# Half of a symmetrising addition moved from VectorE and GpSimd to a ScalarE copy and an accumulating transfer

## What was changed

It acts on steps 4 to 15 of the first layer, on each of the eight graphs. For columns 0 to 1023 VectorE and GpSimd now add 512 columns each. For columns 1024 to 2047 ScalarE copies the flipped block into `work` two steps ahead, and GpSimd then issues a transfer from HBM with an accumulating write (add) onto that copy; the load into `rows` brings only columns 0 to 1023. VectorE waits for the transfer before it multiplies the second half. Steps 0 to 3 are as they were.

```diff
--- before.py
+++ after.py
@@ -65,6 +65,7 @@
     DMA = 16
     EARLY = T - 2
     POOL_COLS = 1024
+    LATE_POOL_COLS = 512
     ACT_COLS = 9
 
     OUT_AFTER, SUM_AFTER, VAR_AFTER, NORM_AFTER = (18, 20), (21, 25), (22, 26), (24, 28)
@@ -171,6 +172,8 @@
         sigmoid_done = sem("sigmoid_done")
         pool_added = sem("pool_added")
         dve_added = sem("dve_added")
+        flipped_copied = sem("flipped_copied")
+        rows_added = [sem(f"rows_added{w}") for w in range(WORKS)]
         k_ready = sem("k_ready")
         deg_ready = sem("deg_ready")
         d_ready = sem("d_ready")
@@ -292,7 +295,7 @@
 
                 sp.wait_ge(pool_added, b * T + (T - SLOTS - J))
                 sp.wait_ge(dve_added, b * T + (T - SLOTS - J))
-                sp.dma_start(rows[:, J % SLOTS, :], src).then_inc(row_loaded[J % SLOTS], DMA)
+                sp.dma_start(rows[:, J % SLOTS, 0:HALF], src[:, 0:HALF]).then_inc(row_loaded[J % SLOTS], DMA)
 
             def store(b, g):
                 sp.wait_ge(x_ready, b * X_ALL + (X_L3 + g + 1))
@@ -622,6 +625,11 @@
                         act.wait_ge(k_used, b * T + (i - 1))
                     act.activation(xs[:, i % 2, :], xa[:, J, :], ACT.Copy, scale=dl0[:, J:J + 1]).then_inc(xs_ready, 1)
 
+                def copy_flipped(i):
+                    act.wait_ge(k_used, b * T + (i - WORKS + 1))
+                    act.activation(work[:, i % WORKS, HALF:N], adjT[:, T - 1 - i, HALF:N],
+                                   ACT.Copy).then_inc(flipped_copied, 1)
+
                 for i in range(T):
                     for h in range(2):
                         act.wait_ge(logits_done, b * 2 * T + (2 * i + h + 1))
@@ -629,6 +637,8 @@
                                        ACT.Sigmoid).then_inc(sigmoid_done, 1)
                     if i >= 1:
                         scale_features(i - 1)
+                    if SLOTS <= i + 2 < T:
+                        copy_flipped(i + 2)
                 scale_features(T - 1)
                 act.wait_ge(l0_done, b + 1)
                 act.wait_ge(k_used, b * T + T - 1)
@@ -822,8 +832,11 @@
                                        adjT[:, J, cut:EARLY * P])
                         cut = EARLY * P
                         dve.wait_ge(adjT_ready, b * 2 * T + 2 * T)
-                    dve.tensor_add(work[:, i % WORKS, cut:N], rows[:, J % SLOTS, cut:N],
-                                   adjT[:, J, cut:N]).then_inc(dve_added, 1)
+                    end = N
+                    if i >= SLOTS:
+                        cut, end = LATE_POOL_COLS, HALF
+                    dve.tensor_add(work[:, i % WORKS, cut:end], rows[:, J % SLOTS, cut:end],
+                                   adjT[:, J, cut:end]).then_inc(dve_added, 1)
 
                 add_row(0)
                 restart()
@@ -833,6 +846,8 @@
                     dve.wait_ge(dve_added, b * T + (i + 1))
                     for h in range(2):
                         dve.wait_ge(sigmoid_done, b * 2 * T + (2 * i + h + 1))
+                        if h == 1 and i >= SLOTS:
+                            dve.wait_ge(rows_added[i % WORKS], DMA * (b * (T - SLOTS) // WORKS + i // WORKS))
                         part = work[:, i % WORKS, h * HALF:(h + 1) * HALF]
                         dve.scalar_tensor_tensor(part, ps[:, 4 + 2 * h:6 + 2 * h, :].rearrange("p a n -> p (a n)"),
                                                  0.5, part, ALU.mult, ALU.mult,
@@ -1053,7 +1068,7 @@
                     if i >= 1:
 
                         pool.wait_ge(dve_added, b * T + i)
-                    cut = POOL_COLS
+                    cut = POOL_COLS if i < SLOTS else LATE_POOL_COLS
                     pool.tensor_add(work[:, i % WORKS, 0:cut], rows[:, J % SLOTS, 0:cut],
                                     adjT[:, J, 0:cut]).then_inc(pool_added, 1)
 
@@ -1062,8 +1077,16 @@
                 add_row(0)
                 pool.wait_ge(adjT_ready, b * 2 * T + 2 * T)
                 add_row(1)
+                def add_by_transfer(i):
+                    J = T - 1 - i
+                    pool.wait_ge(flipped_copied, b * (T - SLOTS) + i - SLOTS + 1)
+                    pool.dma_start(work[:, i % WORKS, HALF:N], rows_of(b, J)[:, HALF:N],
+                                   accum_op=ALU.add).then_inc(rows_added[i % WORKS], DMA)
+
                 for i in range(T):
                     J = T - 1 - i
+                    if SLOTS <= i + 2 < T:
+                        add_by_transfer(i + 2)
                     pool.wait_ge(deg_ready, b * T + (i + 1))
                     power(dl0[:, J:J + 1], deg[:, J:J + 1], 1, d_ready)
                     if i + 2 < T:
```

## The computation

```python
Ws = 0.5 * (W + jnp.swapaxes(W, -1, -2))     # W = adj, 8 x 2048 x 2048 fp32
A = jax.nn.sigmoid(U @ U.T)                  # U is 2048 x 16
K = Ws * A[None, :, :]
deg = jnp.maximum(K.sum(axis=-1), EPS)
d = jax.lax.rsqrt(deg)
K = K * d[:, :, None] * d[:, None, :]
x = layernorm(x + w_scale * jnp.einsum('bnm,bmc->bnc', K, x))
```

## The kernel as it stood

| | before |
|---|---|
| time, median of 3 runs | 2541.26 us |
| profiled execution, its own time | 2542.01 us |
| its span | 2540.2 us |
| busy PE / DVE / ACT / POOL | 92% / 70% / 54% / 33% of the span |
| chain that ended last, by engine | PE 70%, DVE 22%, ACT 3% |
| chain, line 837 (multiply by the sum) / line 825 (VectorE's addition) | 11% / 5% |
| HBM read | 239.86 MB |
| TensorE clock granted | 0.983 of full speed |

### Profiler output for the unedited kernel

How to read it: one execution, slowest core, us unless ns; L and a number is a source line. 1 busy time by engine, 2 the same in 40 slices (tenths; PEclk the granted TensorE clock), 3 DMA queues, 4 the chain that set the end, 5 groups by cost and what they waited for, 6 DMA issues and landing times.

```text
span 2540.2 us, 31718 instructions
## 1 busy us (share of the span) xinstructions
PE 2325.1 (92%) x11584; PEld 1302.0 (51%) x11616; DVE 1784.5 (70%) x3734; ACT 1381.6 (54%) x1594; POOL 846.3 (33%) x665
## 2 busy tenths in 40 slices
PE   6899997999979998799987999879998799988998
PEld 5158451584515745167441674417744277442763
DVE  2889538894488934889358893588836888368884
ACT  6567166571665716667165661657626565265750
POOL 1802327023270233702346023460235503354032
PEclk9999999999999999999999999999999999999999
DMA  8500274002740027300373003730037201371000
GB/s 304 180 1 1 75 242 164 1 1 75 257 149 1 1 88 260 133 1 1 111 254 116 1 3 126 254 100 1 26 120 253 83 1 50 110 255 67 1 1 9
DMA packets 70333, 246.09 MB, mean 97 GB/s; under 512 B 40614, under 2 KB 41508, under 8 KB 41508
## 3 DMA queue, kind: packets, MB, share of 16 engines
q1 hardware_dynamic: 70180, 244.08, 28.0%
HBM read 239.86 MB, written 4.19 MB: 96 GB/s over the span
## 4 chain that ended last, share of the span: by engine, by line
PE 70%; DVE 22%; ACT 3%; issue 2%; POOL 1%; DMA 1%; DVEq 0%; POOLq 0%
PE ps L388 24%; DVE work L837 11%; PE ps L400 9%; PE ps L402 9%; PE ps L401 9%; PE ps L380 8%; DVE work L825 5%; PE ps L414 3%; PE ps L495 2%; ACT adjT L609 2%; PE ps L424 2%; PE ps L478 1%; POOL rstd L1044 1%; DVE work L864 1%; PE ps L482 1%
## 5 line engine op out<-in xcount | busy, mean ns | idle before, releaser
L930 DVE TENSOR_TENSOR adj_lo<-adjT,adj_hi 128x1024 fp32r<-128x1024 f32 x512 | 638.6, 1281 | 60.0 <-PE ps L402 43.2
L668 ACT ACTIVATE adj_hi<-adjT 128x1024 fp32r<-128x1024 f32 x512 | 541.0, 1060 | 203.0 <-PE ps L402 200.9
L400 PE MATMUL ps<-adj_hi,msg_hi 128*128 128x512 f32 x1024 | 412.5, 403 | 11.7 <-DVE adj_lo L930 9.5
L1044 POOL TENSOR_TENSOR rstd<-var,neghalf 128x4 f32<-128x4 f32 (+1 forms) x136 | 147.2, 1082 | 822.2 <-DVE var L786 781.8
L402 PE MATMUL ps<-adj_hi,msg_lo 128*128 128x512 f32 x1024 | 400.2, 391 | 0.0
L401 PE MATMUL ps<-adj_lo,msg_hi 128*128 128x512 f32 x1024 | 399.4, 390 | 0.0
L628 ACT ACTIVATE ps<-ps 128x1024 f32<-128x1024 f32 x256 | 257.4, 1008 | 200.3 <-PE ps L440 199.4
L641 ACT ACTIVATE work<-ps 128x512 f32<-128x512 f32 x96 | 57.4, 598 | 493.5 <-PE ps L388 430.7
L1057 POOL TENSOR_TENSOR work<-rows,adjT 128x1024 f32<-128x1024 f32 x128 | 302.3, 2361 | 67.9 <-DMA rows<-in_adj 50.9
L837 DVE SCALAR_TENSOR_TENSOR work<-ps,work 128x1024 f32<-128x1024 f32 x256 | 304.2, 1223 | 26.4 <-ACT ps L628 15.6
L609 ACT ACTIVATE adjT<-ps 128x1024 f32<-128x1024 f32 x256 | 248.8, 1022 | 119.7 <-PE ps L380 119.2
(11 more groups left out here) (98 smaller groups left out, 2367.9 us busy)
## 6 DMA issues: line engine op xcount, KB each, us to landing
rows<-in_adj SPq DMA_DIRECT2D x224, 1024.0 KB, 4.9
xa<-in_x SPq DMA_DIRECT2D x32, 128.0 KB, 2.5
out_x<-xb SPq DMA_DIRECT2D x32, 128.0 KB, 5.4
adjT<-in_L_gnn_U SPq DMA_DIRECT2D x1, 128.0 KB, 3.0
w<-in_L_gnn_W SPq DMA_DIRECT2D x2, 64.0 KB
b1b<-in_L_gnn_b SPq DMA_DIRECT2D x1, 64.0 KB
b2b<-in_L_gnn_b SPq DMA_DIRECT2D x1, 64.0 KB
mask<-in_nodemask SPq DMA_DIRECT2D x1, 64.0 KB
```

The lines of the kernel that those rows point to most:

```text
L400: pe.matmul(ps[:, g, :], msg_hi[:, k, :], adj_hi[:, h, o, :], start=(k == 0), stop=False)
L668: act.activation(adj_hi[:, n % HI_SLOTS, :, :], piece(n), ACT.Copy).then_inc(hi_ready, 1)
L930: dve.tensor_sub(adj_lo[:, n % LO_SLOTS, :, :], piece(n), adj_hi[:, n % HI_SLOTS, :, :].bitcast(fp32)).then_inc(lo_ready, 1)
```

## Timing with the edit

Change in run time: +1.5%.

The change made the kernel slower: 2580.56 us (median of 4 runs, 2569.06 to 2586.97) against 2541.74 us (4 runs, 2540.52 to 2542.26). The ratio is 1.0148, with a 95% interval of 1.0107 to 1.019. The profiled run took 2585.89 us, its span is 2583.7 us.

The account below looks back on a forecast made before the run. VectorE sets the old 3.85 us step, with GpSimd just as full; transfers were the main doubt, at 3.05 to 4.6 us a step. A chosen 4.05 us step adds 96 x 0.2 = 19 us: 2560 us, range 2506 to 2650.

Parts of the forecast that it names:

- the main doubt: Steps 4 to 15: the transfers themselves; plain half 1.5 us, accumulating half 1.5 to about 3.05, together 3.05 to 4.6 a step.
- VectorE sets the pace and a shorter addition takes 0.61 us from a step: VectorE, steps 4 to 15: halved addition cuts a 3.85 us step to 3.24, at most 58 us in all; not expected.
- ScalarE's third pass puts its own floor at 3.5 us: ScalarE: a third pass of about 1.0 us beside two sigmoids and feature scaling makes its floor about 3.5 us a step.
- GpSimd could pay up to 1.2 us for the issue: GpSimd: saves 1.18 us but must make transfer descriptors, unpriced; above 1.2 us it is slower than before the change.
- An accumulating half costs between 1.5 and 3.05 us of the engines: DMA engines: the accumulating half costs 1.5 us if like a plain one, about 3.05 if reading its destination doubles it.
- A step of 4.05 us, 0.2 above the old one: Steps 4 to 15, eight graphs: 4.05 us a step, estimated from within the bounds; 96 x 0.2 = 19 us more.
- It must land within two steps of the copy: Accumulating transfer: it must also land within two steps of ScalarE's copy; no size given.
- The strongest way to the other side: Accumulating half nearly as cheap as plain, descriptors under 0.9 us: ScalarE's 3.5 us sets the step, 34 us go, 2507 us.

## Looking back

### Why the prediction was right in direction and too low in size

The forecast was slower, 2560 us with a range of 2506 to 2650; measured were 2580.56 us. The direction held and the main doubt was the right one, but the loss was 39 us where 19 were forecast.

**The main cause.** The accumulating transfers land too late. In the profiled run the multiplies of VectorE waited 68.6 us for 48 of the 96. Without the transfers, with all the rest of the change in place, the kernel took 2494.8 us: 47 us under the kernel before, and 86 us under the changed one. Two things make them late, and each was shown alone. First, the addition takes the 16 DMA engines 5.54 us per MB where a plain load takes 2.91. With the row load beside it a step asks 2.9 + 1.5 = 4.4 us of engines that were to serve steps of 3.4 us; the engines' busy share went to about 1.0 and the landing to a median of 7.6 us. (The share by itself isn't the loss: with the row load cut to an eighth and an earlier start it was 0.99 too, but the transfers landed in 5.6 us and the kernel took 2498.5 us.) Plain writes of the same bytes from the same queue landed in 4.4 us, and the kernel took 2515.7 us; with the row load cut to an eighth it took 2515.1 us. Second, the transfer can only be issued when ScalarE's copy is in the buffer, and the buffer is free only two steps ahead, which leaves 5.3 us at the shortest. With the copy sent to an unused place, so that the transfer need not wait for it, the start came about 1 us earlier with the same bytes and as many ScalarE passes, and the kernel took 2543.3 us, 37 us less. The two gains overlap: 65 and 37 us are more than the 86 us that the transfers cost in all.

Point by point:

- VectorE sets the pace and a shorter addition takes 0.61 us from a step: near. Without the transfers a step took 3.37 us, 0.48 less than 3.85; the 512-column addition took 0.68 us, not half of 1.22, so 0.54 us came off.
- ScalarE's third pass puts its own floor at 3.5 us: wrong. Without the transfers, but with the copy in them, steps took 3.37 us on average and 3.31 us at the least, and ScalarE was idle for 0.2 to 0.3 us in each of those looked at, so its floor is near 3.1 us. Its passes are recorded with 1.0 us each but start 0.92 to 0.95 us after one another.
- GpSimd could pay up to 1.2 us for the issue: right as a limit and not reached. The issue took 0.89 us with the addition in it (0.60 as a plain write), and GpSimd had idle time.
- An accumulating half costs between 1.5 and 3.05 us of the engines: it cost 2.9 us, close to the upper bound. The Trainium skill, "Collectives: The Full Stack", section "The bandwidth ceiling: the fold count and why AG ≠ RS ≠ AR", says of the reducing steps of a ring collective that they are slower because the add needs two source reads, and gives a measured ratio of 1.93. The ratio here is near it, 5.54 / 2.91 = 1.90 against the plain loads of the other queue, and 279 / 164 = 1.71 against plain writes of the same bytes from the same queue. No run here shows the two reads themselves.
- A step of 4.05 us, 0.2 above the old one: this is the term that was mis-sized. Measured were 4.30 us, 0.45 above, and 96 x 0.45 = 43 us is the growth of the profiled run. The 0.2 was chosen from between the bounds of the engine time and not worked out, while the cost lay near the upper bound; that it came out within the range owes something to the range's width.
- It must land within two steps of the copy: said, and given no price. The rows allowed one. The transfer's landing time had no row, but ScalarE's three passes before the issue did, and they showed a lead shorter than two steps. A start 1 us earlier gave back 37 of the 86 us that the transfers cost.
- The strongest way to the other side, 2507 us with cheap transfers: this is about what the kernel gives when the transfers are plain writes (2515.7 us), so its condition was the right one and did not hold. That the two times are so near is in part luck: the step was to be set by ScalarE's 3.5 us, but half of the steps took 3.37 us or less, and 9 late transfers lifted the mean to 3.58 us.

### What to carry to other kernels

Moving an addition into a transfer does not make it free: here an added byte took 1.7 to 1.9 times the time of a plain one on the DMA engines. Price it so, and add the loads that already run beside it in that stage. Then compare the landing time under that load with the lead from issue to first use, and count in the lead only what is left after the copy or fill that must be in place first. If the work buffers allow only a short lead, an issue one microsecond earlier is worth a lot: here 37 us, where taking nearly all of the other load off the engines was worth 65 us.

### What the runs showed of the hardware that was not expected

In the stretch of the longest wait shown above, TensorE's granted clock fell. During the 3.60 us wait of VectorE, TensorE was idle for 3.22 us before the logits at 736.17, and the next four product matmuls took 1.98 us, where four of them take 1.08 us before and after (timeline of TensorE in the changed kernel):

```profile
731.87 1.08 PE L427 MATMUL ps<-work,xs 128*64 128x512 f32 x4
736.17 1.03 PE L443 MATMUL ps<-umov,ustat 128*128 128x512 bf16 x2 [3.22 <-DVE work L852]
737.13 1.98 PE L427 MATMUL ps<-work,xs 128*64 128x512 f32 x4
739.39 0.38 PE L443 MATMUL ps<-umov,ustat 128*128 128x512 bf16 x1 [0.28 <-issue]
739.70 1.08 PE L427 MATMUL ps<-work,xs 128*64 128x512 f32 x4
```

The granted clock from 728 to 740 us was 0.86, a mean of the levels 2.4 and 1.2 GHz; it was 1.00 before the change. Slower logits make later sigmoids: VectorE's idle time until a sigmoid was 35.9 us in the changed kernel and 13.9 us without the transfers. These 22 us and the 68.6 us of waits for transfers make 90.6 us, beside the 413.0 - 323.1 = 89.9 us by which the 96 steps differ. That the clock is what lengthened those sigmoid waits is read from the trace, and no run isolates it.

GpSimd's power of one column took 1.46 us in the steps before and 0.93 us in the changed kernel where it followed a wait for the degree, with the same shape. The timelines name a neighbour: VectorE's addition, which reads two SBUF operands at that time. First before, then after:

```profile
727.57 1.22 DVE L825 TENSOR_TENSOR work<-rows,adjT 128x1024 f32<-128x1024 f32 x1
727.73 1.46 POOL L1044 TENSOR_TENSOR dl<-deg,neghalf 128x1 f32<-128x1 f32 x1
```

```profile
736.28 0.68 DVE L838 TENSOR_TENSOR work<-rows,adjT 128x512 f32<-128x512 f32 x1
736.46 0.93 POOL L1059 TENSOR_TENSOR dl<-deg,neghalf 128x1 f32<-128x1 f32 x1 [3.01 <-DVE deg L856]
...
766.64 0.55 POOL L1059 TENSOR_TENSOR dl<-deg,neghalf 128x1 f32<-128x1 f32 x1 [2.94 <-DVE deg L856]
```

In both kernels the power ends 0.4 us after VectorE's addition ends. In the last step of a graph, where VectorE has no addition left, the power takes 0.55 us. So the shorter addition of VectorE seems to have shortened GpSimd's power as well; no run isolates it.

Even as plain writes, 9 of the 96 transfers came late, with landing times of up to 8.6 us, twice the median of 4.4. What held these up stays open.
